# Preparation products of a mixture-of-experts and state-space kernel placed one per macro step, and fewer of them

### What is the reference?

```python
def _route(x, gate_w, gate_bias):                 # 64 experts, 8 groups, top 8
    scores = jax.nn.sigmoid(x @ gate_w.T)
    scores_for_choice = scores + gate_bias[None, :]
    grp = scores_for_choice.reshape(T, NG, E // NG)
    group_scores = jnp.sum(jax.lax.top_k(grp, 2)[0], axis=-1)
    _, gidx = jax.lax.top_k(group_scores, TOPK_GROUP)
    ...
    _, topk_idx = jax.lax.top_k(masked, TOP_K)
    topk_w = jnp.take_along_axis(scores, topk_idx, axis=1)
    topk_w = topk_w / (jnp.sum(topk_w, axis=-1, keepdims=True) + 1e-20) * ROUTED_SCALE
    ...
def _mlp(x, gw, uw, dw):                          # 88 inner rows per expert, every expert on every token
    return jax.nn.silu(x @ gw.T) * (x @ uw.T) @ dw.T
...
    u = up_x @ W_up + b_up                        # the mixer
    left, right = jnp.split(u, 2, axis=-1)
    conv = sum((conv_w[:, k] * xp[:, k:k + Lq, :] for k in range(K))) + conv_b
    x = jax.nn.silu(conv)
    delta = jax.nn.softplus(x @ W_delta + b_delta)
    Bm = x @ W_B + b_B
    Cm = x @ W_C + b_C
    h = dA_t * h + dBx_t                          # a scan over time, 64 states for each of 128 channels
    y_t = jnp.einsum('bdn,bn->bd', h, C_t)
    gated = (y + D_skip * x) * jax.nn.silu(right)
    return gated @ W_down + b_down
...
x = x + 0.5 * _L0_ffn_ref(_layernorm(x), ...)
x = x + _L0_attn_ref(_layernorm(x), ...)
x = x + 0.5 * _L0_ffn_ref(_layernorm(x), ...)
```

### Which lines change?

`product_at` gives each preparation product a slot of its own: the third of a macro step, or the third or fourth of one with five slots. On VectorE, routing pieces and Newton steps of a macro step's first slot come behind its first two scans and ahead of that slot's product. GpSimd waits for the routing piece between its first and second scan term, and takes the third and fourth term one slot earlier. The logits are made from the centred, not yet scaled input in the bank of the variance; the scale is that of the tanh. The routing weights are turned and spread by eight fp32 products with `eye` in place of four transposes and a product. B and C rows come of one product. The steps of the mixer's preparation stand in separate slots. The routing chain has 23 steps in place of 27. The rows of the expert weights are laid out in another order, by halves.

```diff
+LATE_SCANS = {0: 2, 1: 3}
-STARTS = sorted([*range(16, 54, 5), *range(58, FIRST_SLOT, 4), *map(macro_start, range(MACROS)), *range(LAST_SLOT + 11, SLOTS, 1)])
-PARTS = (((2, 0, 4, True),), ((2, 4, 13, True), (3, 13, 15, False)), ((2, 15, 18, True),),
-         ((2, 18, 19, False), (3, 19, 22, True)), ((2, 22, 27, True),))
+GAPS = sorted([*range(16, 54, 5), *range(58, FIRST_SLOT, 4), *map(macro_start, range(MACROS))])
+PARTS = (((0, 0, 3, True),), ((0, 3, 7, True),), ((0, 7, 12, True), (2, 12, 13, False), (3, 13, 14, False)),
+         ((0, 14, 16, True), (2, 16, 17, False), (3, 17, 18, False)), ((0, 18, 20, True),), ((0, 20, 23, True),))
+def product_at(slot):
+    while slot in TAKEN or (slot in IN_MACRO and IN_MACRO[slot][1:] not in ((2, 4), (2, 5), (3, 5))):
+        slot += 1
+    TAKEN.add(slot)
+    return slot
+def exponentials_at(slot):
+    return min(s for s in EXPONENTIALS if s >= slot)
...
-    prepare_at(_exp - 1, _j, VAR)
-    prepare_at(_exp, _j, RSTD)
-    prepare_at(_exp + (2 if _last else 3), _j, SCALE)
-    prepare_at(_exp + (4 if _last else 6), _j, LOGITS)
+    _at = prepare_at(product_at(_at), _j, MEAN)
+    _at = prepare_at(product_at(_at + 2), _j, VAR)
+    _exp = prepare_at(exponentials_at(_at + 1), _j, RSTD)
+    _at = prepare_at(product_at(_exp + 2), _j, SCALE)
+    prepare_at(_at + 3, _j, SPLIT)
+    prepare_at(_exp + 3, _j, TANH)
...
-        _steps = {LN_MEAN: _exp - 4, LN_VAR: _exp - 1, LN_RSTD: _exp, LN_SPREAD: _exp + 3, UP: _exp + 6,
-                  CONV: _exp + 9, DOWN_Z: _exp + 13, EXPS: macro_start(SETS * (_n - 1) + 12)}
+        _steps[LEFT] = product_at(_steps[LN_SPREAD] + 2)
+        _steps[RIGHT] = product_at(_steps[LEFT] + 1)
+        _steps[TAP] = _steps[RIGHT]
+        _steps[CONV] = _steps[TAP] + 1
+        _steps[CONV_X] = _steps[CONV] + 3
+        _steps[DELTA] = product_at(_steps[CONV_X] + 1)
+        _steps[BC] = product_at(_steps[DELTA] + 1)
...
+                if step == ROWS_OUT:
+                    dst = free_bank(("rows", j))
+                    pe.wait_ge(s_vec, (j + 1) * ROUTE_STEPS)
                     for t in range(SUB):
+                        for half in (slice(0, EXPERTS), slice(EXPERTS, P)):
+                            i = mm(dst[half, t * P:(t + 1) * P], score[:, t * EXPERTS:(t + 1) * EXPERTS], eye[:, :])
+                    i.then_inc(s_rw_ps, 1)
...
-                    mm(free_bank(("zb", n)), w_b_sb[:, :], src).then_inc(s_zb, 1)
-                    mm(free_bank(("zc", n)), w_bc_sb[:, :], src).then_inc(s_zc, 1)
+                if step == BC:
+                    mm(free_bank(("zbc", n)), w_bc_sb[:, :], src).then_inc(s_zbc, 1)
...
             for t in range(SLOTS):                     # VectorE
                 m, s, n_slots = IN_MACRO.get(t, (None, 0, 0))
-                if m is not None and s == 0:
+                gap = m is not None and s == 0
+                if gap:
                     for c in range(2):
                         dbx(m, c)
                         scan(m, c)
+                    for j, step, *part in PREPARE.get(t, ()):
+                        if step in (RSTD, ROUTE):
+                            prepare(j, step, *part)
...
                 prod(t)
-                if m is not None and s < 2:
-                    dbx(m, 2 + s)
-                    scan(m, 2 + s)
+                if m is not None and s in LATE_SCANS:
+                    dbx(m, LATE_SCANS[s])
+                    scan(m, LATE_SCANS[s])
...
             for t in range(SLOTS):                     # GpSimd
                 if m is not None and s == 0:
                     term(m, 0)
-                    term(m, 1)
                 for j, step, *part in PREPARE.get(t, ()):
                     if step == ROUTE and part[2]:
                         keep_away(j, part[1])
+                if m is not None and s == 0:
+                    term(m, 1)
                 if t % TILES < ROUTED_TILES:
                     hidden(t)
...
-                if m is not None and s in (1, 2):
-                    term(m, 1 + s)
+                if m is not None and s in LATE_SCANS:
+                    term(m, LATE_SCANS[s])
```

More of the change, by code:

```diff
@@ L67 @@
         IN_MACRO[macro_start(_m) + _s] = (_m, _s, _n)
-MEAN, VAR, RSTD, SCALE, LOGITS, ROUTE, TURN, LAY = range(8)
-ROUTE_STEPS = 27
-FIRST_STEPS = (MEAN, VAR, SCALE, LOGITS)
-PARTS = (((2, 0, 4, True),), ((2, 4, 13, True), (3, 13, 15, False)), ((2, 15, 18, True),),
-         ((2, 18, 19, False), (3, 19, 22, True)), ((2, 22, 27, True),))
-EXTRA = {"first job": 11, "first block": 54, "first decays": 63, "last job": LAST_SLOT + 11}
-STARTS = sorted([*range(16, 54, 5), *range(58, FIRST_SLOT, 4), *map(macro_start, range(MACROS)), *range(LAST_SLOT + 11, SLOTS, 1)])
-EXPONENTIALS = sorted({*map(macro_start, range(MACROS)), *EXTRA.values()})
+EXTRA = {"first job": 11, "first block": 54, "first decays": 64, "last job": LAST_SLOT + 9}
+GAPS = sorted([*range(16, 54, 5), *range(58, FIRST_SLOT, 4), *map(macro_start, range(MACROS))])
+EXPONENTIALS = sorted({*map(macro_start, range(MACROS)), *EXTRA.values()})
+TAKEN = set()
+def product_at(slot):
[5 more added lines that the diff above has]
+    return min(s for s in EXPONENTIALS if s >= slot)
+SKIPS, MIXES = {}, {}
+for _n in range(NBLK):
+    _at = macro_start(SETS * (_n + 1))
+    SKIPS[_at + (2 if _at < LAST_SLOT else 1)] = _n
+    MIXES[product_at(_at + (6 if _at < LAST_SLOT else 3))] = _n
+MIXED_AT = {_n: _at for _at, _n in MIXES.items()}
+MEAN, VAR, RSTD, SCALE, SPLIT, TANH, ROUTE, ROWS_OUT = range(8)
+FIRST_STEPS = (MEAN, VAR, SCALE)
+ROUTE_STEPS = 23
+PARTS = (((0, 0, 3, True),), ((0, 3, 7, True),), ((0, 7, 12, True), (2, 12, 13, False), (3, 13, 14, False)),
+         ((0, 14, 16, True), (2, 16, 17, False), (3, 17, 18, False)), ((0, 18, 20, True),), ((0, 20, 23, True),))
+LAST_PARTS = tuple(((0, *part, False),) for part in ((0, 7), (7, 13), (13, 16), (16, 18), (18, 23)))
 PREPARE = {}
@@ L87, in prepare_at @@
     PREPARE.setdefault(slot, []).append(what)
-for _slot, *_part in ((0, 0, 9), (1, 9, 15), (2, 15, 18), (3, 18, 22), (4, 22, ROUTE_STEPS)):
+    return slot
+for _slot, *_part in ((0, 0, 7), (1, 7, 13), (2, 13, 16), (3, 16, 18), (4, 18, ROUTE_STEPS)):
     prepare_at(_slot, 0, ROUTE, *_part, False)
-prepare_at(5, 0, TURN)
-prepare_at(5, 0, LAY)
+prepare_at(5, 0, ROWS_OUT)
 for _j in range(1, NJOBS):
-    _at = {2: TILES, NJOBS - 1: LAST_SLOT + 7}.get(_j, (_j - 1) * TILES + 2)
+    _layer, _blk = JOBS[_j]
     _last = _j == NJOBS - 1
-    prepare_at(_at, _j, MEAN)
-    _exp = min(s for s in EXPONENTIALS if s >= _at + 3)
-    prepare_at(_exp - 1, _j, VAR)
-    prepare_at(_exp, _j, RSTD)
-    prepare_at(_exp + (2 if _last else 3), _j, SCALE)
-    prepare_at(_exp + (4 if _last else 6), _j, LOGITS)
-    for _start, _parts in zip([s for s in STARTS if s >= _exp + (3 if _last else 4)], PARTS):
-        for _behind, *_part in _parts:
[L106 to L114, removed]
+    _at = max((_j - 1) * TILES + {1: 7, 2: 0}.get(_j, -4), MIXED_AT[_blk] + 2 if _layer else 0)
+    _at = prepare_at(product_at(_at), _j, MEAN)
[4 more added lines that the diff above has]
+    prepare_at(_exp + 3, _j, TANH)
+    _starts = range(_exp + 3, SLOTS) if _last else [s for s in GAPS if s >= _exp + 4]
+    for _start, _parts in zip(_starts, LAST_PARTS if _last else PARTS):
+        for _behind, *_part in _parts:
+            _at = prepare_at(_start + _behind, _j, ROUTE, *_part)
+    _at = prepare_at(product_at(_at + 2), _j, ROWS_OUT)
+    assert _at < _j * TILES, (_j, _at)
+LN_MEAN, LN_VAR, LN_RSTD, LN_SPREAD, LEFT, RIGHT, TAP, CONV, CONV_X, DELTA, BC, EXPS = range(12)
 MIXER = {}
@@ L117 @@
     if _n == 0:
-        _exp = EXTRA["first block"]
-        _steps = {LN_MEAN: _exp - 4, LN_VAR: _exp - 1, LN_RSTD: _exp, LN_SPREAD: _exp + 2, UP: _exp + 4,
-                  CONV: _exp + 5, DOWN_Z: _exp + 7, EXPS: EXTRA["first decays"]}
-    else:
-        _exp = macro_start(SETS * (_n - 1) + 8)
-        _steps = {LN_MEAN: _exp - 4, LN_VAR: _exp - 1, LN_RSTD: _exp, LN_SPREAD: _exp + 3, UP: _exp + 6,
-                  CONV: _exp + 9, DOWN_Z: _exp + 13, EXPS: macro_start(SETS * (_n - 1) + 12)}
+        _steps = {LN_MEAN: 50, LN_VAR: 52, LN_RSTD: EXTRA["first block"], LN_SPREAD: 56, LEFT: 58, RIGHT: 58, TAP: 58,
+                  CONV: 59, CONV_X: 60, DELTA: 62, BC: 62, EXPS: EXTRA["first decays"]}
+    else:
+        _summed = (JOBS.index((0, _n)) + 1) * TILES + LAG - 1
+        _steps = {LN_MEAN: product_at(max(macro_start(SETS * (_n - 1) + 1), _summed + 3))}
+        _steps[LN_VAR] = product_at(_steps[LN_MEAN] + 2)
+        _steps[LN_RSTD] = exponentials_at(_steps[LN_VAR] + 1)
+        _steps[LN_SPREAD] = product_at(_steps[LN_RSTD] + 2)
+        _steps[LEFT] = product_at(_steps[LN_SPREAD] + 2)
[5 more added lines that the diff above has]
+        _steps[BC] = product_at(_steps[DELTA] + 1)
+        _steps[EXPS] = exponentials_at(max(macro_start(SETS * (_n - 1) + 12), _steps[BC] + 1))
     for _s, _at in _steps.items():
```

(163 more changed lines are left out.)

77 lines of the change are left out of this document (24 added, 53 removed).

### Where does the old version spend its time?

One profiled execution on the slowest core, in us unless ns is written; L12 is line 12 of the kernel. 1 busy time (PEld: TensorE's weight loads), 2 busy tenths in 40 slices (PEclk: granted clock), 3 DMA queues, 4 the chain that ended last, 5 costly groups with the idle time before them and its releaser, 6 DMA issues. The chain is left out here.

```text
span 2123.1 us, 25448 instructions
## 1 busy us (share of the span) xinstructions
PE 1953.2 (92%) x7776; PEld 810.9 (38%) x7776; DVE 1699.9 (80%) x2689; ACT 1229.0 (58%) x1803; POOL 1614.4 (76%) x1527
## 2 busy tenths in 40 slices
PE   5999998999899999899999989998999989999999
PEld 2444343333433333334333333343333433333444
DVE  4645888899799887998989879887898798997532
ACT  3434765656566666566666566656656656664322
POOL 1655887888678888887888868876888797888554
PEclk8999999999999999999999999999999999999999
DMA  6001100200011002100120102100200021000000
GB/s 234 0 1 40 32 19 25 60 20 21 16 49 37 21 21 50 39 23 21 38 53 16 25 16 60 31 18 23 60 21 20 25 60 26 21 25 15 1 6 6
DMA packets 43769, 68.58 MB, mean 32 GB/s; under 512 B 13936, under 2 KB 14832, under 8 KB 43248
## 3 DMA queue, kind: packets, MB, share of 16 engines
q1 hardware_dynamic: 43632, 66.95, 12.0%
HBM read 45.93 MB, written 4.19 MB: 24 GB/s over the span
## 5 line engine op out<-in xcount | busy, mean ns | idle before, releaser
L949 POOL TENSOR_TENSOR hid<-hid,rw 128x512 f32<-128x512 f32 x704 | 896.0, 1280 | 378.3 <-DVE hid L841 233.1
L665 ACT ACTIVATE silu_g<-bank 128x512 f32<-128x512 f32 x736 | 427.0, 596 | 744.5 <-PE bank L408 733.6
L408 PE MATMUL bank<-hid,wd 128*128 128x512 f32 x1472 | 762.9, 602 | 6.6 <-POOL hid L949 4.4
L841 DVE SCALAR_TENSOR_TENSOR hid<-bank,silu_g 128x512 f32<-128x512 f32 x736 | 495.2, 680 | 321.5 <-PE bank L408 184.1
L960 POOL TENSOR_TENSOR arena<-arena 128x512 f32<-128x512 f32 x512 | 651.5, 1276 | 72.5 <-DVE arena L869 44.8
L408 PE MATMUL bank<-xh,wu_high 128*128 128x512 f16 x1472 | 443.9, 383 | 55.1 <-DVE hid L841 36.0
L408 PE MATMUL bank<-xh,wg_high 128*128 128x512 f16 x1472 | 442.9, 383 | 38.7 <-ACT silu_g L665 25.8
L859 DVE TENSOR_TENSOR bank<-bank,arena 128x512 f32<-128x512 f32 x512 | 354.8, 693 | 35.0 <-PE bank L408 29.1
L869 DVE TENSOR_TENSOR_SCAN arena<-arena,carry,bank 128x512 f32<-128x512 f32 x256 | 327.7, 1280 | 9.0
L658 ACT ACTIVATE arena<-arena,a_neg 128x512 f32<-128x512 f32 x512 | 327.1, 709 | 1.2
L408 PEld LDWEIGHTS bank<-hid,wd 128*128 128x128 f32 x1472 | 273.4, 192 | 138.3 <-issue 35.0
(11 more groups left out here) (104 smaller groups left out, 803.7 us busy)
## 6 DMA issues: line engine op xcount, KB each, us to landing
arena<-bc_rows SPq DMA_DIRECT2D x512, 64.0 KB, 2.1
arena<-m_sq SPq DMA_DIRECT2D x128, 64.0 KB, 2.0
arena<-m_cent SPq DMA_DIRECT2D x128, 64.0 KB, 2.0
arena<-weights_in SPq DMA_DIRECT2D x11, 512.0 KB, 10.8
wd<-wd_in SPq DMA_DIRECT2D x2, 1472.0 KB, 12.3
bc_rows<-bc_sb SPq DMA_DIRECT2D x8, 256.0 KB, 2.1
out<-x SPq DMA_DIRECT2D x8, 256.0 KB, 2.1
x<-x_in SPq DMA_DIRECT2D x1, 1792.0 KB, 20.2
```

The costliest lines, as they stand in the source:

```text
L408: return pe.matmul(dst, lhsT, rhs, start=start, stop=stop)
L665: act.activation(silu_g[:, t % S_RING * BLK:(t % S_RING + 1) * BLK], bank[:, at(("g", t)), :], ACT.Silu, scale=1.0 / WS).then_inc(s_silu, 1)
L841: dve.scalar_tensor_tensor(hid[:, t % H_RING * BLK:(t % H_RING + 1) * BLK], bank[:, at(("u", t)), :], 1.0 / WS if i < ROUTED_TILES else 1. ...
L949: pool.tensor_tensor(h, h, rw[:, j % 2 * BLK:(j % 2 + 1) * BLK], ALU.mult).then_inc(s_hid, 1)
```

### How fast was the old version?

| | before |
|---|---|
| median of 3 (range), us | 2128.72 (2125.61 to 2129.2) |
| profiled execution: time, span, us | 2124.92, 2123.1 |
| mean granted TensorE clock | 0.988 |
| TensorE matmul busy, us | 1953.2 (92%) |
| VectorE busy, us | 1699.9 (80%) |
| GpSimd busy, us | 1614.4 (76%) |
| ScalarE busy, us | 1229.0 (58%) |

### What was expected?

TensorE was taken to bound the kernel. Waits 61 us, clock 12 and products 2, less 14 of new GpSimd waits, made 61 us off 2128.7, about 2068 us, range 2015 to 2125.

### What happened to the run time?

New time over old: 0.9647, so faster.

The changed kernel takes 2052.21 us (median of 4, 2050.13 to 2054.0) against 2127.16 us (median of 4, 2125.61 to 2129.2) of the kernel before: ratio 0.9647, 95% interval 0.963 to 0.9663, some 75 us faster.

A forecast was written before the change was run, and what follows sets the result against it.

The forecast's parts named there:

- Bound and mechanism: TensorE bounds the kernel, working 1953.2 of 2123.1 us; its waits for ScalarE's SiLU and VectorE's product come from order, not load.
- Two readings behind this: TensorE's waits of 73.6 and 48.7 us are almost all its idle time; each macro step gets at most one preparation product.
- the split of the gain: On TensorE, half of the 122 us of waits for the SiLU and for VectorE's product goes, 61 us.
- routing in VectorE's idle time as a gain: Routing pieces move into the macro step's head, where VectorE idles: it waited 132.6 us for the SiLU; no separate gain sized.
- Clock: TensorE's mean clock of 0.988 means some 25 us lost to half clock; half returns, 12 us.
- Products: On TensorE, the separate B product's 8.2 us go, fp32 products replacing transposes add about 6 us: 2 us less.
- New waits for GpSimd: GpSimd, 76% busy, holds its second scan term until routing is done; 14 us of new waits charged.
- The way to slower that was named: Some 80 routing pieces each delay GpSimd's terms and hidden products 1.3 us; reaching TensorE, 104 us, about 2172 us; slower 0.14.

### Why was the prediction right, and where its steps were off?

The forecast was 2068 us (2015 to 2125), faster; measured were 2052.21 us, 75 us faster than before. The main cause is where ScalarE's and TensorE's preparation steps stand against the exponentials and against VectorE. With the preparation products back in their old slots, and the input's split and the convolution's SiLU back in the slots of their producers on VectorE, the kernel took 2128.53 us, the time of before (ratio 1.0009, 0.9999 to 1.0019), and TensorE's SiLU waits were 93.7 us against 7.9 in the changed kernel.

- Bound and mechanism (TensorE loses its time to ScalarE's SiLU, from order and not from load): right. TensorE's SiLU waits fell from 78.6 to 7.9 us, while ScalarE's work rose from 1229.0 to 1241.0 us. Two mechanisms share this. With the products alone back in old slots the kernel took 2090.68 us, 38 us more: a product near the exponentials needs a bank that only a delayed SiLU frees. With the split of the input and the convolution's SiLU alone back in their producers' slots it took 2077.21 us, 25 us more: ScalarE stood 56.8 and 27.8 us for VectorE there. The Trainium skill, page "PSUM — Partial Sum Buffer", section "Engine vs sequencer instructions", says that ScalarE's queue is strictly first in, first out. The trace of that run agrees: after a stop of 3.10 us at the convolution the tile's SiLU came only after the exponentials too, and TensorE stood 4.76 us.
- Two readings behind this were too broad. The waits for the SiLU and for VectorE's product (122 us) were called almost all of TensorE's idle time; they are 72% of 170 us. And a macro step was said to get at most one preparation product: each has a slot of its own, but in the changed kernel's slot table 20 of the 85 macro steps with such products hold two.
- Step that failed, the split of the gain (half of the SiLU waits and half of the waits for VectorE's product go, 61 of 122 us): nine tenths of the first went, and the second rose from 48.7 to 62.5 us. Together with the SiLU waits ahead of the routing weights' transposes, 57 us of 127 us went, so the sum was near by two errors that cancel, which is luck. What raised the waits for VectorE was not isolated. They trade with the SiLU waits: with the products back in old slots they were 47.7 us, with the split and the convolution back 44.4, with both 31.3.
- Step that failed, routing in VectorE's idle time as a gain: the runs show it as a condition of the new slots; a gain of its own does not show. With routing and Newton steps (the inverse root of the layer norms) put behind the first slot's product (for routing a place that neither kernel has) the kernel took 2130.8 us, and with the Newton steps alone there 2086.71 us, as TensorE's new product slots then come before their data. But with the old slots and the early order kept the time was 2128.53 us.
- Clock (half of 25 us returns, 12 us): fair. The mean granted clock went from 0.988 to 0.997, and TensorE's busy time fell by 11.6 us, of which the products make 2.1; so some 9.5 us returned.
- Products (a wash): right. The separate B product's 8.2 us, the transposes' 6.2 and the fp16 product's 6.1 us went, and the fp32 products took 18.4 us.
- New waits for GpSimd (14 us): mis-sized. TensorE's waits for GpSimd's hidden products rose by 6.2 us, 4.4 to 10.6. The way to slower that was named, routing holding GpSimd back, did occur but hardly reached TensorE: GpSimd stood 79.2 us for routing ahead of its scan terms, where it had not stood for it before, but ahead of its hidden products these waits fell from 114.9 to 16.5 us.
- Left out: the first preparation product no longer stands 10.7 us for the load of the later blocks, and the first scan begins at 202.43 us in place of 213.15. In the kernel with both placements undone the scans also began early (202.13 us), and the gain was lost again in the macro steps.

With their measured sizes the terms add up to 73 of the 75 us: 57 of waits, 9.5 of clock and 2 of products, less 6 for GpSimd, and the 10.7 left out.

Some 2 us lie between the kernel with both placements undone and the kernel before, and are not told apart from zero. The gain needs the two placements; that they would be enough is not shown. What they, the merged products, the shorter routing chain and the early order would each do alone in the kernel before was not tried.

### What carries over to other kernels?

When a fast engine waits for a lightly loaded one that works in order, look for what stands ahead in that engine's program: an instruction that waits for a third engine costs more than its own time, above all right before a stretch in which it can serve nobody. Give each such step a slot some tiles behind its producer, and keep extra users of a shared ring of banks away from such a stretch. Moves of this kind depend on each other: a slot that is chosen for early data can lose its gain if the data's producer is moved back, so undoing one part alone doesn't show what that part is worth.

### What did the runs show that was not expected?

VectorE's second tap takes about 0.75 us alone and 1.64 us when a hidden product of GpSimd has started before it. In the changed kernel all eight fell into such a time; before, three of eight did. The two kernels' rows of that line (duration min/median/max in ns), and the two engines at one place of the changed kernel:

```profile
L814 DVE SCALAR_TENSOR_TENSOR m_sq<-left,vecs,m_cent x8: 751/752/1639, 176.4 to 1674.7; 128x512 f32<-128x512 f32 x8
```

```profile
L843 DVE SCALAR_TENSOR_TENSOR m_sq<-left,vecs,m_cent x8: 1637/1644/1650, 169.8 to 1561.1; 128x512 f32<-128x512 f32 x8
```

```profile
937.56 1.71 POOL L989 TENSOR_TENSOR hid<-hid,rw 128x512 f32<-128x512 f32 x1 [0.97 <-DVE hid L870]
```

```profile
938.17 1.65 DVE L843 SCALAR_TENSOR_TENSOR m_sq<-left,vecs,m_cent 128x512 f32<-128x512 f32 x1
```

The Trainium skill, page "SBUF — State Buffer", section "Who interferes with whom", says that a VectorE instruction with two SBUF inputs contends with a GpSimd instruction that reads SBUF, and calls this an exclusive lock. The trace agrees that the two contend: the tap took about 0.9 us beyond its 0.75 us, beside a GpSimd instruction that ended 1.10 us after the tap began. It does not show that one of them keeps its pace while the other stands still: the GpSimd instruction, which started first, took 1.71 us too, against a mean of 1.28.
